# Fifteen flat steps of a pairwise-interaction kernel given while the embedding rows still arrive

## What was changed

The cells are dealt anew: the tall cells are now the last sixteen row cells (low twins), and the flat cells are ordered by the lowest twin they need, highest first. The fifteen flat steps of tile 0 are steps 0 to 14. Step n is given when 6 + 1.75 n twins (rounded down) have been turned; between steps TensorE turns the one or two twins that came since, and ScalarE copies them out behind the sums of the step before. For these fifteen steps GpSimd takes no part: VectorE sums seven whole pairs (128 x 448) itself, right behind its product. Each of steps 1 to 17 waits for the product of the one before (before: steps 1 and 2). The other 47 steps, fifteen flat and thirty-two tall, follow when all twins are in x.

```diff
+def first_twin(s):
+    return 0 if s[0] == "own" else min(m for m, a, n in pieces(s))
 N_TALL = 16
+NEARLY, EARLY_FROM, EARLY_EVERY = 15, 6, 7
-TALL_CELLS = ROW_CELLS[:N_TALL]
-FLAT_CELLS = ROW_CELLS[N_TALL:] + OTHER_CELLS + [("own",)]
+TALL_CELLS = ROW_CELLS[-N_TALL:]
+FLAT_CELLS = sorted(ROW_CELLS[:-N_TALL] + OTHER_CELLS, key=first_twin, reverse=True) + [("own",)]
...
+def arrived(c, t):
+
+    return 1 + ARRIVALS.index((t, first_twin(FLAT_CELLS[c])))
...
+EARLY = [("flat", c, 0) for c in range(NEARLY)]
+EARLY_AT = [EARLY_FROM + n * EARLY_EVERY // 4 for n in range(NEARLY)]
...
 def step_list():
-    flat = [("flat", c, t) for c in range(len(FLAT_CELLS)) for t in range(TB)]
+    flat = [s for s in (("flat", c, t) for c in range(len(FLAT_CELLS)) for t in range(TB)) if s not in EARLY]
     tall = [("tall", n) for n in range(NTALL)]
-    places = [n * (NSTEP - 4) // (NFLAT - 1) for n in range(NFLAT)]
-    return [flat.pop(0) if k in places else tall.pop(0) for k in range(NSTEP)]
+    places = [NEARLY + n * (NSTEP - NEARLY - 4) // (len(flat) - 1) for n in range(len(flat))]
+    return EARLY + [flat.pop(0) if k in places else tall.pop(0) for k in range(NEARLY, NSTEP)]
...
+            def take_x(first, last):
+                for i in range(first, last):
+                    t, m = ARRIVALS[i]
+                    act.wait_ge(x_in_psum, i + 1)
+                    nc.scalar.activation(x[:, m, t, :], x_ps[:, i % K1, :], ACT.Copy).then_inc(x_ready, 1)
...
             for k in range(NSTEP):
+                if k < NEARLY:
+                    take_x(EARLY_AT[k - 1] if k else 0, EARLY_AT[k])
+                if k == NEARLY:
+                    take_x(EARLY_AT[-1], len(ARRIVALS))
                 if STEPS[k][0] == "flat":
                     add_up(k)
...
             def end_sums(k):
                 t, c, at = z_place(k)
-                dve.wait_ge(quartered, flat_before(k) + 1)
-                pairs = flat_products(k).rearrange("p (r d) -> p r d", d=D)[:, ACT_PAIRS:, 0:D // 4]
+                pairs = flat_products(k).rearrange("p (r d) -> p r d", d=D)[:, ACT_PAIRS:, :]
+                if k < NEARLY:
+                    dve.wait_ge(prod_ready, k + 1)
+                else:
+                    dve.wait_ge(quartered, flat_before(k) - NEARLY + 1)
+                    pairs = pairs[:, :, 0:D // 4]
...
-                if k >= 3 and STEPS[k - 3][0] == "flat":
+                if k < NEARLY:
+                    end_sums(k)
+                elif k >= NEARLY + 3 and STEPS[k - 3][0] == "flat":
                     end_sums(k - 3)
...
+            def turn_x(first, last):
+                for i in range(first, last):
+                    t, m = ARRIVALS[i]
+                    pe.wait_ge(rows_loaded[i], 32)
+                    if i:
+                        pe.wait_ge(x_ready, i)
+                    pair = rows[:, t, 2 * m:2 * m + 2, :].rearrange("p f d -> p (f d)")
+                    nc.tensor.transpose(x_ps[:, i % K1, :], pair, ident[:, :]).then_inc(x_in_psum, 1)
...
             for k in range(NSTEP):
-                if k < CAREFUL and k:
+                if k < NEARLY:
+                    turn_x(EARLY_AT[k - 1] if k else 0, EARLY_AT[k])
+                    pe.wait_ge(x_ready, arrived(*STEPS[k][1:]))
+                if k == NEARLY:
+                    turn_x(EARLY_AT[-1], len(ARRIVALS))
+                    pe.wait_ge(x_ready, len(ARRIVALS))
+                if 0 < k < NEARLY + CAREFUL:
                     pe.wait_ge(prod_ready, k)
                 elif k >= NLEFT:
                     pe.wait_ge(prod_ready, slot_free(k))
```

More of the change, by code:

```diff
@@ L74 @@
 NSTEP = NTALL + NFLAT
+ARRIVALS = [(t, m) for t in range(TB) for m in range(NM - 1, -1, -1)]
+def arrived(c, t):
+    return 1 + ARRIVALS.index((t, first_twin(FLAT_CELLS[c])))
+EARLY = [("flat", c, 0) for c in range(NEARLY)]
+EARLY_AT = [EARLY_FROM + n * EARLY_EVERY // 4 for n in range(NEARLY)]
+assert all(arrived(c, t) < at <= len(ARRIVALS) for (_, c, t), at in zip(EARLY, EARLY_AT))
 def step_list():
-    flat = [("flat", c, t) for c in range(len(FLAT_CELLS)) for t in range(TB)]
+    flat = [s for s in (("flat", c, t) for c in range(len(FLAT_CELLS)) for t in range(TB)) if s not in EARLY]
     tall = [("tall", n) for n in range(NTALL)]
-    places = [n * (NSTEP - 4) // (NFLAT - 1) for n in range(NFLAT)]
-    return [flat.pop(0) if k in places else tall.pop(0) for k in range(NSTEP)]
+    places = [NEARLY + n * (NSTEP - NEARLY - 4) // (len(flat) - 1) for n in range(len(flat))]
+    return EARLY + [flat.pop(0) if k in places else tall.pop(0) for k in range(NEARLY, NSTEP)]
 STEPS = step_list()
@@ L105 @@
 ACT_PAIRS = 9
+CAREFUL = 3
 TURN = 2
-CAREFUL = 3
 H1_SLOT = (NSTEP - 4) % NLEFT
@@ L119, in slot_free @@
     return k - NLEFT + 1 if k < NSTEP - 1 else NSTEP - 2
-ARRIVALS = [(t, m) for t in range(TB) for m in range(NM - 1, -1, -1)]
 W_PIECES = [2] * 15
@@ L135 @@
 SUMS_AT = {AT["tall", NTALL // TALL_CHUNKS * (c + 1) - 1] + NLEFT: c for c in range(TALL_CHUNKS - 1)}
-Z_FLAT_AT = {AT["flat", CHUNK_CELLS * (c + 1) - 1, TB - 1] + 4: c for c in range(FLAT_CHUNKS - 1)}
+LAST_FLAT = [max(AT["flat", i, t] for i in range(CHUNK_CELLS * c, min(CHUNK_CELLS * (c + 1), len(FLAT_CELLS)))
+                 for t in range(TB)) for c in range(FLAT_CHUNKS)]
+Z_FLAT_AT = {max(LAST_FLAT[c], NEARLY) + 4: c for c in range(FLAT_CHUNKS - 1)}
+assert sorted(Z_FLAT_AT.values()) == list(range(FLAT_CHUNKS - 1))
 def build():
@@ L265, in _ @@
                     ).then_inc(rows_loaded[i], 16)
-            for k in range(NSTEP):
+            for k in range(NEARLY, NSTEP):
                 if STEPS[k][0] == "flat":
-                    n = flat_before(k)
+                    n = flat_before(k) - NEARLY
                     pool.wait_ge(prod_ready, k + 1)
@@ L278, in _ @@
         def _(act):
-            for i, (t, m) in enumerate(ARRIVALS):
-                act.wait_ge(x_in_psum, i + 1)
-                nc.scalar.activation(x[:, m, t, :], x_ps[:, i % K1, :], ACT.Copy).then_inc(x_ready, 1)
+            def take_x(first, last):
[3 more added lines that the diff above has]
+                    nc.scalar.activation(x[:, m, t, :], x_ps[:, i % K1, :], ACT.Copy).then_inc(x_ready, 1)
             def add_up(k):
@@ L378, in _ @@
             w_seen = set()
[L379 to L385, removed]
-            pe.wait_ge(picks_ready, 1)
+            pe.wait_ge(picks_ready, 1)
+            def turn_x(first, last):
[6 more added lines that the diff above has]
+                    nc.tensor.transpose(x_ps[:, i % K1, :], pair, ident[:, :]).then_inc(x_in_psum, 1)
             def wait_for_w(i):
@@ L440, in turn_z @@
             def turn_z(c):
-                steps = TB * min(CHUNK_CELLS * (c + 1), len(FLAT_CELLS))
+                steps = flat_before(LAST_FLAT[c]) + 1
                 pe.wait_ge(summed_by_act, steps)
```

## What the kernel has to compute

```python
e = jnp.stack([tbl_f[ids[:, f]] for f in range(32)], axis=1)     # (2048, 32, 64), gathered rows
idx_i, idx_j = np.triu_indices(32, k=1)                          # 496 pairs
left = jnp.einsum('bpd,pde->bpe', e[:, idx_i, :], W)             # a 64x64 matrix for each pair
z = jnp.sum(left * e[:, idx_j, :], axis=-1)                      # (2048, 496)
h = jnp.concatenate([z, dense_ctx], axis=1)
h = jnp.maximum(h @ W_top1 + b_top1, 0.0)                        # 512 -> 512
h = jnp.maximum(h @ W_top2 + b_top2, 0.0)                        # 512 -> 256
y = h @ W_top3                                                   # 256 -> 1
```

## Where the time went without the edit

| | |
|---|---|
| Time, median of 3 runs | 195.64 us (195.33 to 195.86) |
| The profiled execution's own time | 194.41 us |
| Its span on the slowest core | 192.8 us |
| Spans of the eight cores | 186.2 to 192.8 us |
| Busy: PE, PEld | 108.3, 67.0 us |
| Busy: DVE, ACT, POOL | 77.7, 80.7, 94.0 us |
| DMA moved | 12.04 MB |

### Its profile

One profiled execution on the slowest core, in us unless ns is written; L12 is line 12 of the kernel. 1 busy time (PEld: TensorE's weight loads), 2 busy tenths in 40 slices (PEclk: granted clock), 3 DMA queues, 4 the chain that ended last, 5 costly groups with the idle time before them and its releaser, 6 DMA issues.

```text
span 192.8 us, 3080 instructions; the slowest of 8 cores (186.2 to 192.8 us)
## 1 busy us (share of the span) xinstructions
PE 108.3 (56%) x856; PEld 67.0 (35%) x856; DVE 77.7 (40%) x95; ACT 80.7 (42%) x581; POOL 94.0 (49%) x133
## 2 busy tenths in 40 slices
PE   0001211221111111154059999999889999998995
PEld 0000100110000000012035554555657777786682
DVE  0000000000000000002039999999969999988011
ACT  0031111111111111104007989999996999974111
POOL 4777777777777777602004444444434444431000
PEclk9999999999999999999999999999999999999999
DMA  4999999711111111100000000000000000000000
GB/s 92 297 289 315 326 332 294 270 28 27 27 26 26 27 26 27 26 6 0 0 0 3 0 0 7 0 0 5 0 0 3 3 0 3 7 0 3 0 0 0
DMA packets 5506, 12.04 MB, mean 62 GB/s; under 512 B 2161, under 2 KB 2162, under 8 KB 5362
## 3 DMA queue, kind: packets, MB, share of 16 engines
q1 hardware_dynamic: 3442, 9.76, 15.7%
q0 software_dynamic: 2048, 2.10, 5.0%
HBM read 11.85 MB, written 0.00 MB: 61 GB/s over the span
## 4 chain that ended last, share of the span: by engine, by line
another core or an unknown queue 49%; PE 35%; issue 7%; DVE 7%; DVEq 0%; ACT 0%; ACTq 0%
PE left L422 11%; PE left L409 9%; PE sum_ps L435 6%; PE left L454 4%; DVE tall L351 3%; DVE flat L343 3%; PE left L402 2%; PE left L496 2%; DVE z L358 1%; PE x_ps L449 0%; PE left L500 0%; ACT h2T L311 0%; PE left L502 0%; ACT y_sb L313 0%
## 5 line engine op out<-in xcount | busy, mean ns | idle before, releaser
L288 ACT ACTIVATE flat<-flat 128x64 f32<-128x64 f32 x270 | 64.9, 242 | 23.7 <-DVE flat L343 23.7
L343 DVE TENSOR_TENSOR flat<-left,rows 128x1024 f32<-128x1024 f32 x30 | 36.4, 1214 | 90.9 <-remote 88.2
L262 POOL DMA_INDIRECT rows<-tbl,ids_sb x64 | 60.6, 946 | 18.5 <-issue 17.0
L384 PE MATMUL x_ps<-ident,rows 128*128 128x128 f32 x32 | 14.3, 446 | 69.2 <-DMA rows<-tbl,ids_sb 53.8
L288 ACT ACTIVATION_READ_ACCUMULATOR flat<-flat 128x1 f32 x270 | 50.4, 187 | 0.0
L271 POOL TENSOR_TENSOR flat<-flat 128x224 f32<-128x224 f32 x30 | 19.8, 660 | 56.3 <-DVE flat L343 56.3
L351 DVE TENSOR_TENSOR tall<-left,x 128x1024 f32<-128x1024 f32 x32 | 38.9, 1215 | 10.9 <-remote 7.6
L422 PE MATMUL left<-x,w 64*128 64x256 f32 x256 | 36.8, 408 | 4.0 <-DVE flat L343 3.4
L409 PE MATMUL left<-w,x 64*128 64x512 f32 (+2 forms) x192 | 32.3, 447 | 7.6 <-DVE tall L351 6.8
L281 ACT ACTIVATE x<-x_ps 128x128 f32<-128x128 f32 x32 | 8.9, 277 | 61.0 <-PE x_ps L384 34.9
L384 PEld LDWEIGHTS x_ps<-ident,rows 128*128 128x128 f32 x32 | 5.8, 182 | 77.4 <-issue 77.4
(11 more groups left out here) (26 smaller groups left out, 18.1 us busy)
## 6 DMA issues: line engine op xcount, KB each, us to landing
w<-w_cross SPq DMA_DIRECT2D x15, 512.0 KB, 6.3
rows<-tbl,ids_sb POOLq DMA_INDIRECT x64
w_sb<-w SPq DMA_DIRECT2D x1, 1024.0 KB
w_sb<-w SPq DMA_DIRECT2D x1, 512.0 KB
w_own_sb<-w_own SPq DMA_DIRECT2D x1, 256.0 KB
ids_sb<-ids SPq DMA_DIRECT2D x1, 32.0 KB, 1.7
z<-dense SPq DMA_DIRECT2D x1, 16.0 KB
w_sb<-w SPq DMA_DIRECT2D x1, 1.0 KB
```

The source lines that it names most:

```text
L262: pool.indirect_dma_start(rows[:, t, f, :], None, tables[f], bass.IndirectOffsetOnAxis(ap=ids[:, t, f:f + 1], axis=0),).then_inc(rows_load ...
L288: last = nc.scalar.activation(pair, pair, ACT.Copy, accum_out=z[:, t, c, at + r:at + r + 1])
L343: nc.vector.tensor_tensor(out, factors, right, ALU.mult).then_inc(prod_ready, 1)
L384: nc.tensor.transpose(x_ps[:, i % K1, :], pair, ident[:, :]).then_inc(x_in_psum, 1)
```

## On the chip

Change in run time: +28.7%.

The changed kernel takes 251.28 us (median of four executions, 250.96 to 251.62) against 195.49 us (194.41 to 195.86) before: ratio 1.287, 95% interval 1.281 to 1.292. It is 55.8 us slower; the prediction said 199.5 us, with 181 to 208 as its range.

The account below looks back on a forecast made before the run. The gathers bound the front and VectorE's products the rest; fifteen flat steps (22.1 us) move forward, but the early chain ends behind break-even. Sum: 195.6 + 2 + about 2 for part of the pauses, 199.5 us, range 181 to 208.

Parts of the forecast that it names:

- The direction: Whole kernel: slower given 0.55, same 0.07, faster 0.38, with 199.5 us predicted.
- the chain: Early steps: ScalarE's nine sums precede its twin copy, which TensorE's second transposition awaits; 6.8 us with two twins, 3.7 with one.
- its margin: Early steps: the eighteenth step comes at 122 us, 2 us behind break-even.
- break-even point: Last of steps 15 to 17: breaks even if it begins at 98.4 + 22.1 = 120.5 us.
- The slow rate: TensorE's early matmuls: 2.08 us a step was held likelier than the quick 1.04.
- the way to a faster kernel: Early matmuls at 1.04 us: cycles about 5.5 and 2.6, end at 179 to 186 us; faster overall given 0.38.
- the size of the pauses: VectorE's 1.9 and 5.3 us ahead of its first two products: may add 5 to 7 us, about 2 counted.
- The tail end: Behind the last early step: the tail stays as before.
- that last term: TensorE, with two tall steps per flat one: perhaps adds 2 us.

## Review

### Why the prediction was wrong

**The direction and the chain were right, its margin was not.** The chain foreseen was: ScalarE copies a twin only behind nine sums of the step before, and TensorE turns the second twin only behind that copy. Foreseen were 6.8 us a step with two twins between and 3.7 with one, against 4.1 us in which the rows arrive, and the eighteenth step at 122 us, 2 us behind its break-even point. On the undisturbed die (the four cores that showed no pauses) the products are for the most part 6.45 to 6.7 and 3.7 apart, and the eighteenth step begins at 120.96. But the break-even point of 120.5 came from a core with pauses, on which the third step of the old kernel began at 98.37; on core 1, without them, it began at 91.43, which puts the point at 113.5 and the chain 7.5 us behind it. The undisturbed die ends at 197.9 us, 10 above that of the kernel before (187.7). With each step's sums moved behind the next copies and nothing else changed, that die took 169.8 us, so the chain costs it 28 us and turns a gain of 18 into a loss of 10.

**The slow rate was judged rightly.** Whether a step's early matmuls take 2.08 or 1.04 us was named as the way to a faster kernel. On the undisturbed die fourteen of the fifteen steps took 2.08 us, twice the 1.04 of the steady stretch before the change, and the fifteenth, of another form, 3.68 against 1.90 later; the transpositions took 0.45.
**The step that failed is the size of the pauses.** Ahead of VectorE's first two products the trace of the kernel before had pauses of 1.9 and 5.3 us. They were taken for something that might enter the chain of the early steps with 5 to 7 us in all, and the sum took about 2 of it. In the changed kernel they cost 51 us on one die. They are not a start-up cost of VectorE that moves along with its first instructions. They are the visible end of a stretch, from about 27 us to about 97 us, in which one die begins instructions of TensorE, VectorE and ScalarE slowly: 0.73 us or a multiple of it apart on ScalarE, and 10 to 14 us late at some handovers, while their durations and GpSimd's pace stay the same. The old kernel has 78 instructions of TensorE and ScalarE between 27 and 84 us and hides nearly all of it (4 us between the dies); the new one has 450 instructions of the three engines between 27 and 97 on an undisturbed core, and a disturbed one got through 110.

**Main cause, as shown.** The kernel is 56 us slower because the early steps put instructions into the stretch in which GpSimd gathers, and one die begins instructions slowly there. The old kernel with nothing but 135 accumulating copies (270 instructions) added on ScalarE while rows arrive, for which nothing waits, took 235.9 us instead of 194.7, on one die only (233.2 against 188.1). With the early sums all on VectorE the time was still 220.3 us, with one die at 170.5: so it is not ScalarE's alone. With 6.8 MB of weight loads left out it was 251.3 us, unchanged. With half of the gathers left out the pauses ended at 51 instead of about 97 us and the time was 217.1 us. The slower die's span grew by 57 us (191.7 to 248.6): 47 of them are the gap between the dies, which grew from 4 to 51, and 10 are the net loss that the chain behind ScalarE's sums brings to the other die as well.

**What the forecast should have read.** It took all rows from one core, the slowest. A look at core 1 would have shown the same step without a pause (products at 86.40 and 90.06), and so that the pauses belonged to a die. A second sign was there, and it has to be read with care: core 7's transpositions had "issue" in front of them nine times before 45 us, core 1's never. They were not late by it (36.74 against 36.75 us, 37.86 against 37.87, and none by more than 0.6): core 7 has few landings on record (184 against 1,395), so what released them is not shown.

**The tail end.** From the eighteenth step's matmuls to the last sum 59.7 us were foreseen: 79.8 in the kernel before (98.37 to 178.14), less 22.1 for the fifteen steps, and 2 for two tall steps to one flat. On core 4 it was 61.8 (120.96 to 182.80), so that last term was 4 and not 2.

**What stays open: why one die, and what the 0.73 us are.** Which die it is changed (the second in the kernel before as profiled, the first after), but within each session of experiments it was the same die for the old kernel and the changed ones (the second in one, the first in the other), so it is no property of the kernel. Which part of the gathers matters (their issuing, their transfers or the records that they leave) is not separated either.

On the disturbed die the trace itself is thinner. All 3,035 instructions of the changed kernel are on record on every core, but core 1 has 801 updates of semaphores and 199 landings, core 4 has 2,017 and 1,391, and the slow die of the kernel before is as thin (796 and 184 on core 7). The thinning begins at about 15 us (10 updates from 15 to 20 us on core 1, 119 on core 4), ahead of the first slow step. Between 30 and 80 us each core of the disturbed die has 68 to 76 updates on record in every kernel with all 64 gathers, the old one too, and each other core 709 to 938. That is one in 0.66 to 0.74 us whatever the engines do, close to the 0.73 us at which ScalarE's instructions begin. The stretch also outlasts the last gather by 8 us after 32 gathers and by about 15 after 64 (81.6 to about 97), as if something piled up with them and was then worked off. All this would fit a path for records that is full. The Trainium skill, "NOTIFIC — Programmer's Manual", "When the ring fills", lists dropping new records and stalling the producer as choices for a full ring. Whether this happened here no run shows, as every execution was recorded; nor is it shown that the kernel would pause without records. If it would not, the gap of 51 us is a cost of recording, and the change costs what the undisturbed die shows.

Late loading of instructions does not explain the long pauses. Between 27 and 97 us the two queues that load instructions moved two blocks on core 1 of the changed kernel, at 28.04 and 43.25 us, in 0.31 and 0.48 us, and none in the pauses of 54.48 to 64.52 and 83.60 to 92.18. The Trainium skill, "Runtime: NRT & Kernel Launch", "Instruction fetch mechanics", gives blocks of 16 KiB. The trace agrees (queue 8 moved 0.11 MB in 7 packets, before and after).

### What to carry to other kernels

Before work is moved into a stretch where engines look idle, look at that stretch on a core of each die, and at what ended the idle time of even its few instructions: several "issue" or "remote" entries behind inputs long ready meant here that idle engines were no free engines. Compare the times with those of the other die as well, since such an entry can also be a record that is missing. When two duties share an in-order engine, ask which of them the next producer waits for, and put that one first: here that order was worth 28 us on the undisturbed die, and without it the shift cost what it should have earned. A transformed schedule is worth no more than its slowest die, so give both as numbers.

### What the runs showed of the hardware that was not expected

- With 64 gathers issued by GpSimd from about 4 to 82 us, one die of two began ScalarE's instructions 0.73, 1.45 or 2.18 us apart, after bursts at the normal pace (19 instructions in the first, from 27.98 us, then 10 and 8), and held up TensorE and VectorE too; the other die showed none of it in the same execution. The stretch ended about 97 us in the kernel before (core 7's second product at 97.00), and in that with the added copies (normal pace from 97.05), and at 51 us with 32 gathers.
- The gap between the dies hardly depends on how much is done there once it is enough: 51 us in the changed kernel, 54 with its weight loads left out, 52 with its sums later, 46 with no ScalarE sums, 45 with the added copies alone. Between 27 and 97 us the slowest core began only 60 to 121 instructions of TensorE, VectorE and ScalarE in all of these. The kernel before got 121 done there, and asks for no more than 78 of them until 84 us.
- GpSimd was not slowed: on both dies 0.94 us for a gather, and from one to the next 1.21 on the odd cores and 1.25 on the even ones.
